# Moving the add of a bias from GpSimd into VectorE's scaling pass, in a fused attention and low-rank FFN kernel

**Profile.** One profiled execution on the slowest core, in us unless ns is written; L12 is line 12 of the kernel. 1 busy time (PEld: TensorE's weight loads), 2 busy tenths in 40 slices (PEclk: granted clock), 3 DMA queues, 4 the chain that ended last, 5 costly groups with the idle time before them and its releaser, 6 DMA issues.

```text
span 915.1 us, 17546 instructions; the slowest of 8 cores (906.4 to 915.1 us)
## 1 busy us (share of the span) xinstructions
PE 828.3 (91%) x5728; PEld 314.2 (34%) x5728; DVE 557.2 (61%) x635; ACT 540.4 (59%) x762; POOL 142.6 (16%) x186
## 2 busy tenths in 40 slices
PE   3999999999999999999999989999988988888794
PEld 1444333433333333322323333222332323222483
DVE  2647555656676556766668775667776656751715
ACT  1332222466566656577767557778456787666676
POOL 4000000121001014310001530000540000320400
PEclk9999999999999999999999999999999999999997
DMA  8999550010000026001113301113201100503202
GB/s 132 168 173 116 58 91 3 2 25 1 2 1 1 2 50 182 1 1 47 47 47 140 91 2 47 47 66 139 74 1 47 48 1 1 186 1 100 85 2 93
DMA packets 9876, 53.05 MB, mean 58 GB/s; under 512 B 1216, under 2 KB 1216, under 8 KB 6720
## 3 DMA queue, kind: packets, MB, share of 16 engines
q0 software_dynamic: 2592, 17.83, 13.3%
q1 hardware_dynamic: 7200, 34.10, 11.3%
HBM read 61.36 MB, written 12.58 MB: 81 GB/s over the span
## 4 chain that ended last, share of the span: by engine, by line
PE 75%; DVE 8%; ACT 6%; issue 6%; DMA 4%; POOL 1%; DVEq 0%; SPq 0%; ACTq 0%; POOLq 0%
PE PU L552 13%; PE AVP L665 8%; PE PU L536 7%; PE PU L647 7%; PE PU L565 6%; PE AVP L670 5%; PE PU L720 5%; PE PU L651 5%; PE PU L733 4%; PE PU L683 3%; DMA xr<-xr 2%; ACT pt L1003 2%; PE PU L604 2%; PE PU L758 2%; DVE xr L926 2%
## 5 line engine op out<-in xcount | busy, mean ns | idle before, releaser
L1003 ACT ACTIVATE pt<-PU 128x1024 bf16<-128x1024 f32 (+1 forms) x320 | 282.0, 895 | 161.8 <-PE PU L651 152.4
L863 DVE TENSOR_REDUCE mxs<-PU 128x2 f32<-128x1024 f32 x192 | 234.5, 1225 | 146.5 <-PE PU L536 139.1
L1103 POOL TENSOR_SCALAR_AFFINE_SELECT pt<-pt 128x256 bf16<-128x256 bf16 x128 | 53.4, 419 | 590.6 <-ACT pt L1003 589.9
L552 PE MATMUL PU<-x_bf,wqk_bf 128*128 128x512 bf16 x512 | 121.0, 383 | 16.4 <-DMA wqk_bf<-wqk 15.1
L665 PE MATMUL AVP<-pt,v_all 128*64 128x512 bf16 (+3 forms) x640 | 118.8, 369 | 11.2 <-DVE q_all L898 5.0
L647 PE MATMUL PU<-q_all,k_all 64*128 64x512 bf16 (+3 forms) x640 | 115.2, 356 | 11.9 <-ACT pt L1003 4.5
L651 PE MATMUL PU<-negm,c 64*128 64x512 bf16 (+3 forms) x640 | 113.8, 349 | 0.0
L670 PE MATMUL AVP<-pt,ones 128*64 128x512 bf16 (+3 forms) x640 | 112.1, 351 | 0.0
L536 PE MATMUL PU<-k_all,q_all 64*128 64x512 bf16 (+3 forms) x576 | 97.6, 352 | 12.3 <-ACT pt L1003 4.8
L552 PEld LDWEIGHTS PU<-x_bf,wqk_bf 128*128 128x128 bf16 x512 | 46.3, 98 | 75.5 <-issue 26.1
L665 PEld LDWEIGHTS AVP<-pt,v_all 128*64 128x64 bf16 x640 | 36.1, 107 | 101.9 <-issue 94.7
(11 more groups left out here) (97 smaller groups left out, 885.7 us busy)
## 6 DMA issues: line engine op xcount, KB each, us to landing
w<-w SPq DMA_DIRECT2D x12, 1024.0 KB, 6.0
xr<-xr SPq DMA_DIRECT2D x16, 512.0 KB, 8.1
out<-xr SPq DMA_DIRECT2D x16, 512.0 KB, 2.7
x_bf<-xc POOLq DMA_DIRECT2D x4, 1024.0 KB, 41.1
wqk_bf<-wqk POOLq DMA_DIRECT2D x8, 512.0 KB, 25.0
w<-w POOLq DMA_DIRECT2D x1, 4096.0 KB, 97.8
k_all<-w SPq DMA_DIRECT2D x4, 1024.0 KB, 10.7
wv_bf<-wv POOLq DMA_DIRECT2D x2, 1024.0 KB, 46.4
```

What stands on the lines that cost most here:

```text
L552: mm = e.matmul(PU[:, lo:lo + 512], wqk_bf[:, o:o + 128], x_bf[:, 4096 * c + 512 * cc:4096 * c + 512 * cc + 512], start=(cc == 0), stop=(c ...
L863: e.reduce_max(partial(p)[:, :, ii, 2 + kc:3 + kc], both(s), axis=AX.X).then_inc(s_ud, 1)
L1003: e.activation(pt[n % NPT][:, :].rearrange("q (h w) -> q h w", h=2)[:, :, 0:w], both(s, w), AF.Exp).then_inc(s_ua, 1)
```

**Timings so far.**

| | before |
|---|---|
| time, median of 3 | 914.88 us |
| the profiled execution's time | 916.61 us |
| its span (slowest core; all cores 906.4 to 915.1) | 915.1 us |
| TensorE busy | 828.3 us, 91% |
| VectorE busy | 557.2 us, 61% |
| ScalarE busy | 540.4 us, 59% |
| GpSimd busy | 142.6 us, 16% |
| granted TensorE clock, mean of the slowest core | 0.978 |

**Computes.**

```python
def attn(x, w_qkv, w_proj):                       # x: (8, 2048, 1024), 16 heads of 64
    q, k, v = heads(einsum('btc,oc->bto', x, w_qkv))
    a = where(causal, einsum('bhqd,bhkd->bhqk', q, k) / 8, -inf)
    e = exp(clip(a, -100, 100) - max); p = e / (sum(e) + 1e-6) + 1e-8
    out = einsum('bhqk,bhkd->bhqd', p / sum(p), v)
    return einsum('btc,oc->bto', out, w_proj)

def ffn(x, U1, V1, b1, U2, V2, b2):               # 1024 -> 256 -> 4096 -> 256 -> 1024
    H = gelu((x @ U1) @ V1 + b1)
    return ((H @ U2) @ V2) + b2

x = layernorm(x + attn(x, w_qkv, w_proj))         # (x - m) / sqrt(v + 1e-5)
x = layernorm(x + ffn(x, U1, V1, b1, U2, V2, b2))
```

**Patch.**

`nb` becomes one pass of VectorE that computes row x factor + b2; ahead of it a product of one column makes mean x factor (`mr`). The mean's part is subtracted later, in the pass of VectorE that adds the FFN's product to the row: (product - mr) + row. For the halves of the last chunk (`v3`) the form is the same, on 512 columns. GpSimd's add of b2, the last hunk, and its semaphore are gone. Four figures of the model in `order()` change too: ScalarE's credit for idle time, the weight of the projection stream, the cost of `nb`, and the delay from `nb` to `v3`; so the list of steps is another one.

```diff
 AHEAD, CAP = 250, 1000
-IDLE = {"ACT": 0.5, "DVE": 0.3, None: 0.0}
-WEIGHT = {"tail": 900, "value": 700, "score": 1000, "maximum": 800, "projection": 100}
+IDLE = {"ACT": 0.55, "DVE": 0.3, None: 0.0}
+WEIGHT = {"tail": 900, "value": 700, "score": 1000, "maximum": 800, "projection": 0}
...
         if k == "v3":
-            return max(got(("qe", s[1] // 2 % 2)), got(("nb", s[1])) + 6200)
+            return max(got(("qe", s[1] // 2 % 2)), got(("nb", s[1])))
...
-            place(("nb", s[1]), "DVE", end[s] + late, 1900)
+            place(("nb", s[1]), "DVE", end[s] + late, 2900)
...
             elif kind == "nb":
                 tt = s[1]
                 t = tt % 4
-                if tt >= 4 * LAST:
-                    e.wait_ge(s_n1, tt + 1)
-                e.tensor_scalar(xr[t][:, :], xr[t][:, :], mv[:, 2 * t:2 * t + 1], rst[:, t:t + 1],
-                                ALU.subtract, ALU.mult).then_inc(s_nb, 1)
+                if tt == 0:
+                    e.wait_ge(s_b2, 16)
+                e.wait_ge(s_n1, tt + 1)
+                e.tensor_tensor(mr[:, t:t + 1], mv[:, 2 * t:2 * t + 1], rst[:, t:t + 1],
+                                ALU.mult).then_inc(s_mr, 1)
+                e.scalar_tensor_tensor(xr[t][:, :], xr[t][:, :], rst[:, t:t + 1], b2b[:, :],
+                                       ALU.mult, ALU.add).then_inc(s_nb, 1)
+                n_nb[tt] = len(n_nb) + 1
+                e.wait_ge(s_mr, n_nb[tt])
...
             elif kind in ("pj", "v2") and s[-1] != 0 or kind == "v2":
                 tt = s[1]
                 t = tt % 4
-                e.wait_ge(s_xc if kind == "pj" else s_xb, tt + 1)
-                e.tensor_add(xr[t][:, :].rearrange("q (h w) -> q h w", h=2), both(name),
-                             xr[t][:, :].rearrange("q (h w) -> q h w", h=2)).then_inc(s_ud, 1)
+                row = xr[t][:, :].rearrange("q (h w) -> q h w", h=2)
+                if kind == "pj":
+                    e.wait_ge(s_xc, tt + 1)
+                    e.tensor_add(row, both(name), row).then_inc(s_ud, 1)
+                else:
+                    e.wait_ge(s_nb, n_nb[tt])
+                    e.scalar_tensor_tensor(row, both(name), mr[:, t:t + 1], row, ALU.subtract,
+                                           ALU.add).then_inc(s_ud, 1)
...
-            elif kind == "nb":
-                tt = s[1]
-                t = tt % 4
-                if tt == 0:
-                    e.wait_ge(s_b2, 16)
-                e.wait_ge(s_nb, tt + 1)
-                e.tensor_tensor(xr[t][:, :], xr[t][:, :], b2b[:, :], ALU.add).then_inc(s_xb, 1)
```

More of the change, by code:

```diff
@@ L404, in build_nc @@
     nmr = alloc(stack, "nmr", [128, 4], F32)
+    mr = alloc(stack, "mr", [128, 4], F32)
     grpB = ExitStack()
@@ L460, in build_nc @@
     s_n1 = sem("s_n1")
+    s_mr = sem("s_mr")
     s_nb = sem("s_nb")
@@ L468, in build_nc @@
     s_th = sem("s_th")
-    s_xb = sem("s_xb")
     s_n2 = sem("s_n2")
@@ L835, in dve @@
         n_stats = 0
+        n_nb = {}
         for s in steps:
@@ L904, in dve @@
                 row = xr[t][:, 512 * hf:512 * hf + 512]
-                if hf == 0:
-                    e.wait_ge(s_xc if kind == "pk" else s_xb, tt + 1)
-                e.tensor_add(row, PU[:, lo:lo + 512], row).then_inc(s_ud, 1)
+                if kind == "pk":
+                    if hf == 0:
+                        e.wait_ge(s_xc, tt + 1)
+                    e.tensor_add(row, PU[:, lo:lo + 512], row).then_inc(s_ud, 1)
+                else:
+                    e.wait_ge(s_nb, n_nb[tt])
+                    e.scalar_tensor_tensor(row, PU[:, lo:lo + 512], mr[:, t:t + 1], row,
+                                           ALU.subtract, ALU.add).then_inc(s_ud, 1)
                 e.wait_ge(s_ud, emptied[s])
```

**Outcome.** New time over old: 0.9976, so close to no change.

In 18 runs of each the kernel before takes 915.6 us and the kernel after 913.81 us (medians); the ratio is 0.9976, with a 95% interval of 0.9968 to 0.9983. The change makes the kernel faster by 0.24%, some 2 us, where 908 us and 0.8% had been forecast.

The account below looks back on a forecast made before the run. TensorE, busy 91% of the span, was taken to bound the kernel; 6 us fewer waits, with VectorE's -3 us close to nothing and the reordering several us either way, led to 908 us, range 899 to 918 us.

Parts of the forecast that it names:

- shifts idle time by several us either way: List of steps, ordered anew by four changed figures of the order's model: idle time moves several us, faster or slower.
- strongest rival: New order places row work or score steps worse: TensorE waits 10 us more, giving 925 us; slower had chance 0.16.
- The adds slow what runs beside them: Sixteen GpSimd adds, 41.7 us, mostly off the chain, stretch VectorE's scaling passes (2.83 against 0.80 us) and delay selects.
- some 6 us of waits in three chunks: Casts and selects ahead of each of three chunks' next products: 1 to 2 us apiece, 6 us gained.
- VectorE's sum is close to nothing: VectorE's layer-norm passes: -12 us of overlap plus 9 us of added work, -3 us; the gain is in the waits.
- 12 us of overlap saved: VectorE's scaling passes and casts beside GpSimd adds: 16 x 0.28 + 12 x 0.66, about 12 us.
- 9 us of wider passes: Scaling passes with two full inputs, 6.5 us, plus sixteen tiny products, 2.5 us, added to VectorE's sum.

**Why the prediction was wrong.**

The forecast was 908 us, 0.8% faster; the kernel became 0.24% faster. The mechanism that it named was there. What it entered into its sum as nothing, the new list of steps, took about half of the gain back.

**Main cause.** The change is two changes. Moving the add of b2 from GpSimd into VectorE's pass, on an unchanged list of steps, makes the kernel 0.55% faster (912.04 against 917.16 us, ratio 0.9945, 0.9931 to 0.9958). The new list of steps, which comes with four new figures in the order's model, takes part of it back: alone, with the adds still on GpSimd, it makes the kernel 0.18% slower (918.39 us, ratio 1.0018, 1.0009 to 1.0026), and under the new arithmetic it turns 0.9945 into 0.9976.

**The new list "shifts idle time by several us either way": the step that failed.** The forecast said this and then entered it into the sum as nothing. Under the new arithmetic it was worth about 0.31% (0.16 to 0.46% by the two intervals), some 2.8 us of 915.6 us, on the slow side. The forecast's strongest rival was of this kind, more waits for TensorE by a worse order, at 10 us. Neither the sign nor the size could be read from the trace of before, but how much is at stake can be measured: the same new arithmetic came to 0.9945, 0.9976 and 1.0144 of the time before on three lists that differ in two to four figures. The profiles put the largest part of the loss in the FFN's second product (the GELU's output times U2), which on the new list waits for ScalarE to finish exponentials and GELUs: 6.7 us of idle time in the mean over the eight cores against 1.8 us. That reading was not tested by an edit, and which of the four figures costs the most is open. A wait for the last chunk's loads, which the new list does show, is not the difference: with those loads made early both lists gain about 0.3%, and the new one stays 0.33% behind (912.17 against 908.83 us).

**The adds slow what runs beside them: right, and larger than said.** Forecast: some 6 us of waits in three chunks. With the adds taken out and nothing in their place, so without b2, the kernel took 908.77 us, 0.93% or 8.5 us less. It goes the way that the forecast told: a cast of VectorE takes 2.53 us beside an add and 0.81 us without one, the transposes wait for it, and selects of GpSimd stand behind adds. The gain came in two of the three chunks: from the first cast to the end of the first low-rank product, the new arithmetic on the old list was 0.3, 2.8 and 3.2 us shorter. The forecast did not see that the pause is paid a second time: after a pause the granted clock was 0.50 for 3 us (1.2 of 2.4 GHz), and sixteen matmuls took 5.26 us where they take 3.63 us at the full clock. Over the eight cores, 3.9 us of the gain without the adds is less idle time of TensorE and 4.4 us is less busy time for the same products.

**VectorE's sum is close to nothing: right as a sum, wrong as a price.** The forecast set 12 us of overlap saved against 9 us of wider passes and ended at -3 us. Both terms came out: VectorE's busy time, a mean of 557.2 us over the eight cores, was 545.2 us without the adds and 555.0 us with the wider passes on the same list. The wider pass takes 1278 ns, as estimated (1.2 us), and 0.80 us before. But the two sides of that sum are not worth the same to TensorE: the 10 us of wider passes and small products cost 0.38%, 3.5 us, where the forecast had nothing. What grew in the traces is the value product's wait for the VectorE pass that empties its sums, 3.5 to 5.1 us; no run tested that by an edit. The Trainium skill (VectorE: DVE Perf Modes, § Mode 2×_2P) says that a float32 pass with one tensor input in SBUF can use both read ports for two results a cycle, and that a pass with two tensor inputs can't; 0.80 us against 1.28 us for the same 1024 columns agrees.

**Luck.** The arithmetic by itself gained 5 us, close to the 6 us of the forecast, but from two terms that were each off: 8.5 us in place of 6 us for the adds, and 3.5 us in place of nothing for the wider passes.

**The sum with what was measured:** -8.5 us for the adds, +3.5 us for the wider passes, +2.8 us for the list, -2.2 us in all, which is the 0.24%. The last two terms are differences of neighbouring ratios, so the sum closes by construction and is no check of its own; the list measured by itself, under the old arithmetic, cost 0.18%, 1.7 us.

**What to carry to other kernels.**

When a change also changes the input of a scheduler, its new order is a change of its own: time the new arithmetic on the old order before anything is concluded from the total. Work on an engine with little to do is not free where it shares a path with a neighbour or stands in one queue with short steps that others wait for: 41.7 us of adds, off the chain for the most part, cost 8.5 us. Here GpSimd's queue held both a wait for a load and short steps that TensorE waited for, and issuing that load early gave about 0.3% on either list; it is worth a try wherever a queue mixes the two.

**What the runs showed of the hardware.**

- What a float32 pass of VectorE over 1024 columns in SBUF takes beside a GpSimd add depends on which began first (kernel before, all eight cores). Alone a cast or scaling pass takes 0.76 to 0.82 us and an add 2.33 to 2.37 us. The 48 passes that began before an add kept to 0.80 to 0.81 us, and the adds that began beside a running pass took 2.78 to 2.82 us. Of the 69 passes that began during an add, 68 ended 0.55 us after the add's end, whatever their start, and so took up to 2.85 us (the other one began 23 ns before the add's end and took 0.80 us). So the pass waits for the add to end rather than sharing with it.
- A pass with an input in PSUM is not stretched (1206 to 1225 ns on core 7, beside an add or not).
- The other way round, the new pass with two inputs in SBUF slows GpSimd: on the timeline of core 7 with the new arithmetic on the old list a select that begins during such a pass takes 1.11 us and ends 0.26 us after it, against 0.41 us alone. One select on each of the eight cores does so.

```profile
520.75 1.27 DVE L959 SCALAR_TENSOR_TENSOR xr<-xr,rst,b2b 128x1024 f32<-128x1024 f32 x1
...
521.17 1.11 POOL L1120 TENSOR_SCALAR_AFFINE_SELECT pt<-pt 128x256 bf16<-128x256 bf16 x1 [0.36 <-ACT pt L1020]
```

- Taking short pauses from TensorE raised the granted clock: over the stretches of chunks 2 and 3 from 0.93 to 1.00.
